# A macaron block (MoE, attention, MoE): large fetches in the last stretch, normalisation on ScalarE in the first

### What is the reference?

```python
def _moe(x, Wr, br, W1, b1, W2, b2):
    logits = xt @ Wr + br
    top_vals, top_idx = jax.lax.top_k(logits, TOP_K)
    ...
    gate = jax.nn.softmax(sparse_logits, axis=-1)
    h = jax.nn.relu(jnp.einsum('td,edh->teh', xt, W1) + b1)
    y = jnp.einsum('teh,ehd->ted', h, W2) + b2
    out = jnp.einsum('ted,te->td', y, gate)
...
x = x + 0.5 * _L0_ffn_ref(_layernorm(x, axis=-1), ...)
x = x + _L0_attn_ref(_layernorm(x, axis=-1), Wq, Wk, Wv, Wo)
x = x + 0.5 * _L0_ffn_ref(_layernorm(x, axis=-1), ...)
```

### Which lines change?

In the last stretch the 16 fetches of two tiles (for each of the two choices) become five: three of 8 tiles and two of 4. Each has a place of its own, the first three in `xn`, the last two in `xn` or `w1f` as far as it holds, so SyncE issues all ten transfers with no wait between. VectorE's adds cover 8 or 4 tiles each. The output leaves in five stores, issued by ScalarE after the adds of each part. In the first stretch the normalisation of groups 2 and 3 goes to ScalarE as `scale * x + bias`, for which VectorE computes `less_mean` once; that of group 1 stays on VectorE. The split of `b2` moves to an earlier place in VectorE's order.

```diff
+        LAST = ((0, 8), (8, 16), (16, 24), (24, 28), (28, 32))
+        LAST_ROW = TOPK * D
+        XN_HOLDS = RING * W[0] * TOPK * DW // LAST_ROW // 8 * 8
+        xn_flat = xn[:, :, :, :].rearrange("p n k c -> p (n k c)")
+
+        def last_rows(m):
+
+            first, end = LAST[m]
+            flat, at = (xn_flat, first) if end <= XN_HOLDS else (w1f_flat, first - XN_HOLDS)
+            return flat[:, at * LAST_ROW:(at + end - first) * LAST_ROW].rearrange("p (k t d) -> p k t d", k=TOPK, d=D)
...
             def fetch_last(m):
-                wait_some(sp, added, B + m - LAST_U + 1 if m >= LAST_U else 0)
+                first, end = LAST[m]
                 for k in range(TOPK):
-                    sp.dma_start(y_last[:, m % LAST_U, k, :, :], ys_v[:, k, m * UT:(m + 1) * UT, :]
-                                 ).then_inc(fetched_last[m % LAST_U], 16)
+                    sp.dma_start(last_rows(m)[:, k, :, :], ys_v[:, k, first:end, :]).then_inc(fetched_last[m], 16)
...
-            def store_out(k):
-                n = NT // 4
-                sp.wait_ge(added, B + B // 4 * (k + 1))
-                sp.dma_start(out_v[:, k * n:(k + 1) * n, :], xres[:, k * n:(k + 1) * n, :]).then_inc(out_stored, 16)
-
-            for m in range(B):
+            for m in range(len(LAST)):
                 fetch_last(m)
-                if m >= B // 4 and m % (B // 4) == 1:
-                    store_out(m // (B // 4) - 1)
-            store_out(3)
-            sp.wait_ge(out_stored, 16 * 4)
+            sp.wait_ge(out_stored, 16 * len(LAST))
...
+            def first_norm(m):
+
+                act.wait_ge(scales_done, 1)
+                for t in range(W[0]):
+                    c = m * W[0] + t
+                    last = nc.scalar.activation(row_of(0, m, 0, t)[:, 0:D - 1], xres[:, c, 0:D - 1], ACT.Identity,
+                                                bias=less_mean[:, c:c + 1], scale=rstd[:, c:c + 1])
+                last.then_inc(ln_done, 1)
...
             for m in range(1, UNITS[0]):
                 route_x(0, m, m % 2)
+                if m + 1 < UNITS[0]:
+                    first_norm(m + 1)
                 high_weights(range(2 * m, 2 * m + 2))
                 route_e(0, m, m % 2)
...
             expert_tiles(1)
+            for m, (first, end) in enumerate(LAST):
+                act.wait_ge(added, B + m + 1)
+                act.dma_start(out_v[:, first:end, :], xres[:, first:end, :]).then_inc(out_stored, 16)
...
+            def add_last(m):
+
+                first, end = LAST[m]
+                xr, rows = xres[:, first:end, :], last_rows(m)
+                dve.wait_ge(fetched_last[m], 16 * TOPK)
+                nc.vector.tensor_tensor(xr, xr, rows[:, 0, :, :], ALU.add).then_inc(add_chain, 1)
+                dve.wait_ge(add_chain, B + m + 1)
+                nc.vector.tensor_tensor(xr, xr, rows[:, 1, :, :], ALU.add).then_inc(added, 1)
...
             variance_to_scale(rest, 1)
-            for m in range(1, UNITS[0]):
-                first_norm(m)
+            dve.wait_ge(ln_chain, 2 * LN_LINKS)
+            nc.vector.scalar_tensor_tensor(out=less_mean[:, rest], in0=mean[:, rest], scalar=-1.0, in1=rstd[:, rest],
+                                           op0=ALU.mult, op1=ALU.mult).then_inc(scales_done, 1)
+            first_norm(1)
             gates(0, 0, 0)
             split_b1()
+            split_b2()
...
             place(2)
-            split_b2()
...
-            for m in range(B):
-                add_rows(1, m, 0)
+            for m in range(len(LAST)):
+                add_last(m)
```

More of the change, by code:

```diff
@@ L96, in macaron_kernel @@
         stats = sb("stats", [P, NT, 6])
-        mean, dif, rstd, var, half, newton = (sb(n, [P, NT]) for n in ("mean", "dif", "rstd", "var", "half", "newton"))
+        mean, dif, rstd, var, half, newton, less_mean = (
+            sb(n, [P, NT]) for n in ("mean", "dif", "rstd", "var", "half", "newton", "less_mean"))
         guess = sb("guess", [P, NT], I32)
@@ L138, in macaron_kernel @@
         rh, rl = sb("rh", [P, 2, HC, SLOT_T], F16), sb("rl", [P, 2, HC, SLOT_T], F16)
-        LAST_U = RING * W[0] * TOPK * DW // (TOPK * UT * D)
-        y_last = xn[:, :, :, :].rearrange("p n k c -> p (n k c)")[:, 0:LAST_U * TOPK * UT * D].rearrange(
-            "p (u k t d) -> p u k t d", u=LAST_U, k=TOPK, t=UT)
+        LAST = ((0, 8), (8, 16), (16, 24), (24, 28), (28, 32))
[6 more added lines that the diff above has]
+            return flat[:, at * LAST_ROW:(at + end - first) * LAST_ROW].rearrange("p (k t d) -> p k t d", k=TOPK, d=D)
         ysb = sb("ysb", [P, YB, SH, D])
@@ L239, in macaron_kernel @@
         b2_chain = sem("b2_chain")
+        scales_done = sem("scales_done")
         table_chain, table_done, padded = sem("table_chain"), sem("table_done"), sem("padded")
@@ L248, in macaron_kernel @@
             sem(n) for n in ("stats_done", "aggr_done", "root_chain", "rstd_done"))
-        fetched_last = [sem(f"fetched_last{u}") for u in range(LAST_U)]
+        fetched_last = [sem(f"fetched_last{m}") for m in range(len(LAST))]
         out_stored = sem("out_stored")
@@ L1108, in attention_step @@
                 if project:
-                    add_rows(0, b, 1 - par(i, odd), i - 2 if route else None)
+                    add_rows(b, i - 2 if route else None)
                 if project or route:
@@ L1403, in expert_tiles, with add_rows @@
                 tiles(tile_step)
-            def add_rows(ffn, m, u, other=None):
-                n = ffn * B + m
+            def add_rows(m, other=None):
                 if other is not None:
                     dve.wait_ge(res_done, other + 1)
[L1410 to L1416, removed]
-                for h in range(TOPK):
[L1418 to L1425, removed]
+                rows = yg[:, m % YG, :, :, :]
+                dve.wait_ge(fetched[m % YG], 16 * TOPK * UT * (m // YG + 1))
+                for h in range(TOPK):
+                    for t in range(UT):
+                        c = m * UT + t
+                        last = nc.vector.scalar_tensor_tensor(
+                            out=xres[:, c, :], in0=rows[:, h, t, :], scalar=gate[:, h, c:c + 1], in1=xres[:, c, :],
+                            op0=ALU.mult, op1=ALU.add)
                     if h == 0:
@@ L1429, in add_rows @@
                             batch_stats(other, NT_B).then_inc(beside_done, 1)
-                        dve.wait_ge(add_chain, n + 1)
+                        dve.wait_ge(add_chain, m + 1)
                 last.then_inc(added, 1)
-                dve.wait_ge(added, n + 1)
+                dve.wait_ge(added, m + 1)
+            def add_last(m):
[5 more added lines that the diff above has]
+                nc.vector.tensor_tensor(xr, xr, rows[:, 1, :, :], ALU.add).then_inc(added, 1)
             first, rest = slice(0, W[0]), slice(W[0], NT)
```

### What does the profiler show before the change?

One profiled execution on the slowest core, in us unless ns is written; L12 is line 12 of the kernel. 1 busy time (PEld: TensorE's weight loads), 2 busy tenths in 40 slices (PEclk: granted clock), 3 DMA queues, 4 the chain that ended last, 5 costly groups with the idle time before them and its releaser, 6 DMA issues.

```text
span 702.1 us, 25589 instructions
## 1 busy us (share of the span) xinstructions
PE 555.6 (79%) x9812; PEld 461.5 (66%) x9828; DVE 535.8 (76%) x1576; ACT 331.0 (47%) x821; POOL 401.0 (57%) x667
## 2 busy tenths in 40 slices
PE   2676899999926988888888888888866989999900
PEld 2445689999924766666667766666754879888800
DVE  6899777777725788899878999878864887777734
ACT  1232344554504556666666666645633545455400
POOL 3477777840127355777777777664553667665610
PEclk9986899999967899999999999999977999999965
DMA  7621364332211000111101101110001254333166
GB/s 217 182 62 50 107 179 124 90 90 87 77 37 32 18 18 18 33 34 33 33 25 31 33 28 33 33 30 14 16 17 51 75 141 116 93 81 90 58 180 191
DMA packets 65946, 50.12 MB, mean 71 GB/s; under 512 B 7996, under 2 KB 59452, under 8 KB 65830
## 3 DMA queue, kind: packets, MB, share of 16 engines
q1 hardware_dynamic: 57190, 30.70, 16.1%
q0 software_dynamic: 8640, 17.78, 7.9%
HBM read 25.28 MB, written 23.15 MB: 69 GB/s over the span
## 4 chain that ended last, share of the span: by engine, by line
PE 49%; DVE 29%; issue 6%; POOL 5%; ACT 4%; DMA 3%; SPq 3%; POOLq 0%; DVEq 0%; ACTq 0%
PE psum L1622 7%; PE psum L1722 5%; PE psum L1762 5%; DVE w1f L1073 5%; PE psum L1724 5%; PE psum L1723 5%; PE psum L1763 5%; PE psum L1761 5%; DVE krow L1103 3%; DVE qrow L1103 2%; PE psum L1711 2%; ACT w1f L819 2%; PE psum L1592 2%; DMA xn<-result_rows 2%; PE psum L1568 1%
## 5 line engine op out<-in xcount | busy, mean ns | idle before, releaser
L1351 DVE SCALAR_TENSOR_TENSOR rl<-psum,rh 128x512 f16<-128x512 f32 x156 | 104.6, 690 | 39.4 <-ACT rh L910 39.4
L1762 PE MATMUL psum<-w2l,rh 128*128 x624 | 115.7, 219 | 0.1
L1763 PE MATMUL psum<-w2h,rl 128*128 x624 | 115.7, 219 | 0.0
L1761 PE MATMUL psum<-w2h,rh 128*128 x624 | 113.1, 219 | 0.0
L910 ACT ACTIVATE rh<-psum 128x512 f16<-128x512 f32 x156 | 93.2, 597 | 40.1 <-PE psum L1724 35.4
L717 POOL DMA_INDIRECT result_rows<-ysb,y_row x78 | 74.8, 959 | 46.1 <-DVE ysb L1370 31.5
L1722 PE MATMUL psum<-gh,w1h 128*128 128x256 f16 x312 | 86.9, 279 | 5.7 <-DVE gl L1346 3.5
L1723 PE MATMUL psum<-gl,w1h 128*128 128x256 f16 x312 | 86.4, 277 | 0.0
L1724 PE MATMUL psum<-gh,w1l 128*128 128x256 f16 x312 | 86.4, 277 | 0.0
L670 POOL DMA_INDIRECT xn<-expert_rows,y_at_i x64 | 62.5, 977 | 31.4 <-DMA expert_rows<-ysb 16.4
L659 POOL DMA_INDIRECT first_rows<-xn,slot_i x64 | 62.8, 981 | 28.7 <-issue 18.9
(11 more groups left out here) (271 smaller groups left out, 1353.8 us busy)
## 6 DMA issues: line engine op xcount, KB each, us to landing
xg<-dispatch_rows SPq DMA_DIRECT2D x39, 130.0 KB
xg<-first_rows SPq DMA_DIRECT2D x39, 128.0 KB
expert_rows<-ysb SPq DMA_DIRECT2D x39, 128.0 KB
xn<-result_rows SPq DMA_DIRECT2D x32, 128.0 KB, 2.8
xres<-in_L_attn_x_dram SPq DMA_DIRECT2D x4, 512.0 KB, 6.2
w1f<-in_L_ffn_W_dram SPq DMA_DIRECT2D x1, 2048.0 KB, 9.2
out_dram<-xres SPq DMA_DIRECT2D x4, 512.0 KB, 3.5
result_rows<-ysb,y_row POOLq DMA_INDIRECT x78
```

What stands on the lines that cost most here:

```text
L1351: nc.vector.scalar_tensor_tensor(out=rl[:, u, 2 * h:2 * h + 2, :].rearrange("p j s -> p (j s)"), in0=z[2 * u + h], scalar=0.0, in1=rh[:, u ...
L1761: nc.tensor.matmul(o, rh[:, u, j, a], wh, start=False, stop=False)
L1762: nc.tensor.matmul(o, rh[:, u, j, a], wl, start=False, stop=False)
L1763: last = nc.tensor.matmul(o, rl[:, u, j, a], wh, start=False, stop=(j == HC - 1))
```

### How fast was the old version?

| | |
|---|---|
| median of 3 (lowest to highest) | 700.75 us (700.42 to 703.11) |
| profiled execution, its own time | 703.83 us |
| its span in the trace | 702.1 us |
| busy: PE, DVE, ACT, POOL | 555.6, 535.8, 331.0, 401.0 us |
| mean granted clock of TensorE | 0.919 |
| results fetched: DMA issues, KB each | 32, 128 |
| output stored: DMA issues, KB each, us to landing | 4, 512, 3.5 |

### Faster or slower?

The edit saved 1.2% of the run time.

The changed kernel is faster: 691.64 us (median of six executions, 688.94 to 694.84) against 701.17 us (six, 698.29 to 703.66) for the kernel before, a ratio of 0.9876 with a 95% interval of 0.9852 to 0.9901. By that ratio it takes 8.7 us less (6.9 to 10.4). The ratio on record is not the quotient of the two medians, which stand 9.5 us apart; that too lies within the interval. The profiled execution took 690.62 us, with a span of 688.9 us.

A forecast was written before the change was run, and what follows sets the result against it. The first stretch was held bound by VectorE and by SyncE's wait for scatters, the last by its transfers. Gains of 0.8 and 4.5 us summed to 5.3 us, so 695.5 us, range 692.5 to 699.5.

The forecast's parts named there:

- the rate of the transfers: Last stretch: 6.3 MB moved at 262 GB/s, the rate of the loads of x at the start, would take 24.0 us.
- the start and the end, for which it had allowed 2.3 us: Last stretch: about 1.3 us until data flow, and about 1 us that the last adds and last store stick out.
- the transfers and not the adds would set the length: Last stretch: wider adds, about 10 us in all against 13.6 us before, would hide behind the transfers.
- waits of fetches for freed buffers: Last stretch: these, and the adds' waits for fetches (2.54 us before the last four), would go away.
- only about 0.8 us would arrive: First stretch: of about 4 us taken off VectorE, about 0.8 us would be gained, the rest becoming waiting for tile 1.
- SyncE waits for GpSimd's scatters: First stretch: SyncE's queue waits 18.2 us for group 1's scatters before it may load tile 1; the scatters do not move.
- The rival: Last stretch: ten transfers advance together, landing near 689 us; adds start only then, time near 704 us; chance of slower 0.04.

### Why was the prediction right in direction and too small?

**Outcome and main cause.** The kernel became faster by 8.7 us (ratio 0.9876, 0.9852 to 0.9901), where 5.3 us had been forecast: 691.64 us against 695.5, with a range from 692.5. The last stretch is the cause: its transfers no longer wait on the order and the pace at which SyncE issues them. In the traces it shrank from 30.8 to 22.6 us, by 8.2 us, and with the last stretch alone changed the kernel again took 22.6 us for it and a ratio of 0.9875. With the first stretch alone changed the ratio was 1.0007 (0.9982 to 1.0032).

**The step that failed: the rate of the transfers.** The prediction divided the 6.3 MB of the last stretch by 262 GB/s, the mean rate of the loads of x from 2 to 10 us, and so gave the stretch 24.0 us for its bytes, 26.3 in all. That window held the start and the end of the loads. The same trace of the kernel before, cut finer (bounds, length, busy times, granted clock, DMA share, GB/s):

```profile
2.50:3.00 0.50, 0.00 (x0) 0.00 (x0) 0.00 (x0) 0.00 (x0) 0.43 (x3) 1.00 0.34 54
3.00:3.50 0.50, 0.00 (x0) 0.00 (x0) 0.00 (x0) 0.00 (x0) 0.15 (x1) 1.00 1.08 328
3.50:4.00 0.50, 0.00 (x0) 0.00 (x0) 0.00 (x0) 0.00 (x0) 0.00 (x0) 1.00 1.15 349
4.00:5.00 1.00, 0.00 (x0) 0.00 (x0) 0.00 (x0) 0.00 (x0) 0.00 (x0) 1.00 1.18 321
5.00:6.00 1.00, 0.00 (x0) 0.00 (x0) 0.91 (x5) 0.00 (x0) 0.00 (x0) 1.00 1.19 289
6.00:7.00 1.00, 0.00 (x0) 0.00 (x0) 0.97 (x7) 0.00 (x0) 0.00 (x0) 1.00 1.20 291
7.00:8.00 1.00, 0.00 (x0) 0.00 (x0) 0.86 (x9) 0.00 (x0) 0.00 (x0) 1.00 1.20 290
8.00:9.00 1.00, 0.00 (x0) 0.00 (x0) 0.83 (x6) 0.00 (x0) 0.00 (x0) 1.00 1.20 290
9.00:10.00 1.00, 0.00 (x0) 0.00 (x0) 0.83 (x6) 0.00 (x0) 0.00 (x0) 1.00 0.74 169
```

With the queue full, loads of rows of 512 B ran at 290 GB/s from 5 to 9 us, and so did the fetches of the last stretch. In their first 2 us the loads ran faster, at up to 349; why is not shown. The stores held a higher rate: in the changed kernel with its stores put back on SyncE, 347 GB/s once only stores were left. The 4.19 MB of fetches at 290 GB/s are 14.5 us, the 2.10 MB of stores at 347 are 6.0 us, together 20.5 us for the bytes, where the prediction had 24.0. That leaves 2.1 us of the 22.6 for the start and the end, for which it had allowed 2.3 us. That the transfers and not the adds would set the length was right: 10.1 us of adds lie within the 22.6 us. One term, the rate, was mis-sized by 3.5 us. Even the 290 GB/s that stood in the trace of before would have given 21.7 us for all bytes, a stretch of 24.0 us and a gain of 6.8 us in it.

**A wait that was not there.** The prediction also said that waits of fetches for freed buffers would go away. The trace of the kernel before has none in this stretch; what held SyncE were its stores. The sum went by bytes and a rate, so this did not change it. With all ten fetches queued ahead of the stores neither wait holds a fetch back.

**What held the DMA engines back.** Before, they were fed at 205 GB/s, for two reasons. The first is the stores in SyncE's order: SyncE waited 7.1 us at them for adds, 3.7 us of it with fetches standing behind. With the stores alone moved to ScalarE, and small fetches kept, the stretch fell from 30.8 to 26.5 us, though SyncE now waited 2.2 us for full buffers. The second is the small fetches: issuing one costs SyncE 0.51 us, and 128 KB in 0.51 us is 257 GB/s, less than the engines can move. With places of their own, wider adds and five stores, but still 128 KB each, the stretch took 25.2 us; with large fetches, 22.6. So of the 8.2 us, 4.3 came with the stores' move, 2.6 with the size of the fetches, and 1.3 with the places, the adds and the fifth store, which no run took apart. The order of these steps matters: once all large fetches stand in the queue ahead, stores on SyncE cost only 0.3 us (22.9). The Trainium skill says, in "DMA: Bandwidth & Descriptors", section "Issuing engines are not separate DMA queues", that DMAs from different engines end up on the same 16 DMA engines and that issuing from several saves only the time to start them. Where all large fetches stood ahead of the stores the traces agree: the move to ScalarE was worth 0.3 us. Where small fetches stood behind the stores it was worth 4.3 us, more than the 1.5 us that issuing the four stores took (0.38 us each): the 3.7 us of waits for adds that held SyncE's fetches back went with them. The Trainium skill adds in the same section that this time is usually small beside the transfer; here it is not, since 0.51 us stands against 0.45 us, the time of 128 KB at 290 GB/s.

**The first stretch.** The prediction said that of the 4 us taken off VectorE only about 0.8 us would arrive, since SyncE waits for GpSimd's scatters before it can load tile 1. The wait is there as forecast: TensorE now stands 2.3 us for those rows (0.7 before), and its first expert matmul starts at 72.45 us instead of 73.05. Of these 0.6 us, 0.1 was left one tile later (the first tile's result is stored at 79.73 us instead of 79.83), with TensorE's clock rising later. Two stretches of the changed kernel:

```profile
72.40:77.20 4.80, 4.75 (x23) 3.53 (x24) 2.14 (x4) 1.72 (x4) 3.79 (x4) 0.50 0.26 82
77.20:79.00 1.80, 1.80 (x30) 1.73 (x29) 1.23 (x2) 0.93 (x2) 1.29 (x2) 0.98 0.43 127
```

and one of the kernel before:

```profile
76.60:79.00 2.40, 2.40 (x34) 2.21 (x32) 1.98 (x4) 1.28 (x3) 1.79 (x3) 0.95 0.35 105
```

The granted clock is 0.50 (the level of 1.2 GHz) until 77.2 us after and until about 76.8 us before, with TensorE busy almost throughout. From the first expert matmul on that is 1.0 us more at half the clock, an estimated 0.5 us of work, which fits what was lost. With the first stretch alone changed it rose at about 75.0 us, so the rise moves from run to run. Whether the 0.8 us arrives stays open: the interval of the kernel with the first stretch alone changed spans 3.5 us. What that interval excludes is that the first stretch, alone, supplied the missing 3.4 us.

**The rival.** The fear that all ten queued transfers would advance side by side and land together, which would have given 704 us, did not come true: the first part landed 6.0 us after the first fetch was issued (adds at 672.28 us), and the others followed 3.6, 3.4, 3.1 and 2.3 us apart.

### What carries over to other kernels?

Before dividing bytes by a rate, cut the window to where the queue is full, and price loads and stores apart; a mean over a stretch with a start and an end in it is too low by as much as they take. Where one engine issues all transfers, compare its time for one issue with the time of the transfer itself, and look for a wait of its own that holds back transfers behind it: either makes bandwidth look scarce. Work taken off a busy engine pays only as far as the next limit behind it, here the scatters of another engine.

### What did the runs show of the hardware?

Stores of 512-B rows, alone, held 347 GB/s, and loads of the same rows held 290 after a start of about 2 us at up to 349. With both in flight, from 677 to 685 us, the changed kernel moved 302 to 346 GB/s in all. A SyncE issue of 128 KB took 0.47 us, 0.51 with the gap, and now and then 1.3 us once stores ran beside the fetches. TensorE's clock rose to its upper level at about 75.0, 76.8 and 77.2 us in three traces whose expert matmuls began at 72.47, 73.05 and 72.45 us.
